# Position's bf16 tiles copied with two batches interleaved before they are stored, and the far numbers moved in the order of ACT and PE

## The diff under test

A new buffer `tiled` holds every part with the two batches' runs of 64 positions side by side. After each part DVE makes two copies (q and k, 128 x 1024 bf16 each) from `parts` to `tiled`, and SP stores two tensors per part out of `tiled`, in runs of 256 bytes, where it stored four out of `parts`, in runs of 128 bytes. ACT copies part 0 ahead of the far numbers where it copied it behind them; PE computes the far matmuls ahead of those of v. The layout in DRAM is unchanged.

```diff
+        tiled = sb("tiled", [P, 2, 3, 2, TOK // HQ, 2, HQ], BF16)
...
-        STORES = 3 * 6 + 2
+        STORES = 3 * 4 + 2
...
-                        for tiles, first in (("q_tiles", 0), ("k_tiles", 2)):
-                            for half in range(2):
-                                dst = scratch[tiles][part, par * TOK // HK:(par + 1) * TOK // HK, :, :, bass.ds(g // 2 * 2 + half, 1)]
-                                sp.dma_start(dst.rearrange("t d h g s -> (d h) (t g) s"),
-                                             parts[:, par, part, first + half, :].rearrange("p (t s) -> p t s", s=HK)
-                                             ).then_inc(stored[par], 16)
+                        sp.wait_ge(part_tiled, g * 3 + part + 1)
+                        for i, tiles in enumerate(("q_tiles", "k_tiles")):
+                            dst = scratch[tiles][part, par * TOK // HK:(par + 1) * TOK // HK, :, :, bass.ds(g // 2 * 2, 2)]
+                            sp.dma_start(dst.rearrange("t d h g s -> (d h) t (g s)"),
+                                         tiled[:, par, part, i].rearrange("p t a s -> p t (a s)")).then_inc(stored[par], 16)
...
+                def tile_part(g, par, part):
+                    if part == 0:
+                        dve.wait_ge(stored[par], START + g // 2 * STORES * 16)
+                    for i in range(2):
+                        ins = nc.vector.tensor_copy(tiled[:, par, part, i].rearrange("p t a s -> p a t s"),
+                                                    parts[:, par, part, 2 * i:2 * i + 2].rearrange("p a (t s) -> p a t s", s=HQ))
+                    ins.then_inc(part_tiled, 1)
...
                     nc.vector.tensor_tensor(rest[:, :], qk32[:, :], parts[:, par, 0].rearrange("p a t -> p (a t)"),
                                             ALU.subtract).then_inc(rest1, 1)
+                    tile_part(g, par, 0)
                     dve.wait_ge(v_psum, g + 1)
...
                     nc.vector.tensor_tensor(parts[:, par, 2].rearrange("p a t -> p (a t)"), rest[:, :],
                                             parts[:, par, 1].rearrange("p a t -> p (a t)"), ALU.subtract).then_inc(part3, 1)
+                    tile_part(g, par, 1)
+                    dve.wait_ge(part3, g + 1)
+                    tile_part(g, par, 2)
...
-                    wait_count(pe, v_ready, g)
-                    for t in range(TT):
-                        for c in range(DC):
-                            ins = nc.tensor.matmul(psV[:, t, :], xT[:, par, c, t * P:(t + 1) * P], wv[:, c, :],
-                                                   start=c == 0, stop=c == DC - 1)
-                    ins.then_inc(v_psum, 1)
                     pe.wait_ge(qk32_ready, g * 4 + 4)
                     for half in range(2):
                         first = ((1 - par) * 2 + half) * TOK + par * (TOK - FAR_W)
                         ins = nc.tensor.matmul(psQK[0:HG, half, 0:FAR_W], far_w[:, :], qk32[:, first:first + FAR_W], start=True, stop=True)
                     ins.then_inc(far_psum, 1)
+                    wait_count(pe, v_ready, g)
+                    for t in range(TT):
+                        for c in range(DC):
+                            ins = nc.tensor.matmul(psV[:, t, :], xT[:, par, c, t * P:(t + 1) * P], wv[:, c, :],
+                                                   start=c == 0, stop=c == DC - 1)
+                    ins.then_inc(v_psum, 1)
...
+                    act.wait_ge(qk32_ready, g * 4 + 4)
+                    act.wait_ge(stored[par], START + g // 2 * STORES * 16)
+                    nc.scalar.activation(parts[:, par, 0].rearrange("p a t -> p (a t)"), qk32[:, :], ACT.Copy).then_inc(part1, 1)
                     act.wait_ge(far_psum, g + 1)
                     wait_count(act, far_step, g * 4)
                     nc.scalar.activation(far32[:, :, :], psQK[0:HG, 0:2, 0:FAR_W], ACT.Copy, scale=(4.0, -1.0)[par]).then_inc(far_copied, 1)
-                    act.wait_ge(qk32_ready, g * 4 + 4)
-                    act.wait_ge(stored[par], START + g // 2 * STORES * 16)
-                    nc.scalar.activation(parts[:, par, 0].rearrange("p a t -> p (a t)"), qk32[:, :], ACT.Copy).then_inc(part1, 1)
```

More of the change, by code:

```diff
@@ L158, in project @@
         qk32_ready, part1, rest1, part2, part3 = (sem(n) for n in ("qk32_ready", "part1", "rest1", "part2", "part3"))
-        v_ready = sem("v_ready")
+        v_ready, part_tiled = sem("v_ready"), sem("part_tiled")
         far_psum, far_copied, far_step = sem("far_psum"), sem("far_copied"), sem("far_step")
@@ L346, in group @@
                         transpose_x(g + 1, 1 - par)
+                    pe.wait_ge(qk32_ready, g * 4 + 4)
+                    for half in range(2):
+                        first = ((1 - par) * 2 + half) * TOK + par * (TOK - FAR_W)
+                        ins = nc.tensor.matmul(psQK[0:HG, half, 0:FAR_W], far_w[:, :], qk32[:, first:first + FAR_W], start=True, stop=True)
+                    ins.then_inc(far_psum, 1)
                     wait_count(pe, v_ready, g)
@@ L352, in group @@
                     ins.then_inc(v_psum, 1)
[L353 to L357, removed]
                 pe.wait_ge(weights_in, 8 * 16)
```

## The program it belongs to

```python
q = (hidden_states @ Wq.T + bq).reshape(B, S, HEADS, HEAD_DIM)
k = (hidden_states @ Wk.T + bk).reshape(B, S, HEADS, HEAD_DIM)
v = (hidden_states @ Wv.T + bv).reshape(B, S, HEADS, HEAD_DIM)
scores = jnp.einsum('bqhd,bkhd->bhqk', q, k) / math.sqrt(HEAD_DIM)
distance = pos_q[:, None] - pos_q[None, :]
pos_emb = dist_emb[MAX_POS - 1 + distance]
scores = scores + jnp.einsum('bqhd,qkd->bhqk', q, pos_emb)
scores = scores + jnp.einsum('bkhd,qkd->bhqk', k, pos_emb)
probs = jax.nn.softmax(scores, axis=-1)
ctx = jnp.einsum('bhqk,bkhd->bqhd', probs, v)
...
x = x + _L0_attn_ref(_layernorm(x, axis=-1), ...)
x = x + _L0_ffn_ref(_layernorm(x, axis=-1), ...)
```

## Baseline

| what | value |
|---|---|
| time before, median of 3 runs | 5089.81 us (5087.62 to 5093.93) |
| profiled execution, its own time | 5086.67 us |
| its span | 5085.0 us |
| busy over the span | PE 89%, DVE 71%, ACT 60%, POOL 13% |
| last store issued in `project`, L192 | 400.56 us |
| first load of `position` issued, L463 | 405.12 us |
| last part 2 of `project` computed, L315 | 385.21 + 2.56 us |
| 120 to 200 us: busy PE, DVE, ACT, POOL | 55.24, 30.75, 26.10, 24.37 us of 80 |
| 120 to 200 us: granted clock of PE, DMA share, GB/s | 0.79, 0.76, 175 |

### Its profile

One profiled execution on the slowest core, in us unless ns is written; L12 is line 12 of the kernel. 1 busy time (PEld: TensorE's weight loads), 2 busy tenths in 40 slices (PEclk: granted clock), 3 DMA queues, 4 the chain that ended last, 5 costly groups with the idle time before them and its releaser, 6 DMA issues. The chain is left out here.

```text
span 5085.0 us, 125880 instructions
## 1 busy us (share of the span) xinstructions
PE 4505.1 (89%) x45504; PEld 3505.3 (69%) x45504; DVE 3611.4 (71%) x6042; ACT 3049.4 (60%) x3888; POOL 671.1 (13%) x1047
## 2 busy tenths in 40 slices
PE   6666999999899897999999999999999986888774
PEld 3336999999899896666666666666666654555553
DVE  4444777777677676999999999999999963344433
ACT  3334666666566564888888888888888851222221
POOL 2332101101110110000000000000000001132343
PEclk8776887888788786999999999999999988999987
DMA  6779999999999999888888888888888884244455
GB/s 163 175 180 304 384 385 385 383 387 377 380 374 390 377 379 342 256 258 257 255 266 252 263 257 260 255 264 254 261 255 264 251 260 165 95 150 137 146 167 177
DMA packets 1051060, 1371.32 MB, mean 270 GB/s; under 512 B 286980, under 2 KB 875396, under 8 KB 1043084
## 3 DMA queue, kind: packets, MB, share of 16 engines
q1 hardware_dynamic: 1023948, 1216.07, 72.8%
q0 software_dynamic: 26880, 152.09, 9.3%
HBM read 737.07 MB, written 630.52 MB: 269 GB/s over the span
## 5 line engine op out<-in xcount | busy, mean ns | idle before, releaser
L569 DVE TENSOR_TENSOR z<-q_ps,units 128x1024 f32<-128x1024 f32 x928 | 1128.5, 1224 | 478.0 <-PE q_ps L498 175.6
L848 DVE CUSTOM_DVE_ANT_1 scores<-qk_ps,a_z 128x1024 f32<-128x1024 f32 x1024 | 1253.9, 1225 | 203.2 <-PE qk_ps L726 175.4
L530 ACT ACTIVATE units<-k_ps 128x1024 f32<-128x1024 f32 x928 | 976.5, 1059 | 612.8 <-PE k_ps L512 412.8
L805 ACT ACTIVATE probs<-scores,minus_max 128x1024 f32<-128x1024 f32 x1024 | 1172.5, 1145 | 47.1 <-DVE minus_max L848 47.1
L745 PE MATMUL pt_ps<-a_ident,probs 128*128 128x128 f32 x8192 | 1100.2, 277 | 1.3 <-ACT probs_t L812 0.8
L745 PEld LDWEIGHTS pt_ps<-a_ident,probs 128*128 128x128 f32 x8192 | 893.3, 142 | 161.4 <-issue 156.6
L498 PE MATMUL q_ps<-falling,queries 96*128 96x128 bf16 x7424 | 869.1, 273 | 123.3 <-DVE z L569 122.1
L512 PE MATMUL k_ps<-rising,keys 96*128 96x128 bf16 x7424 | 861.1, 273 | 43.1 <-DMA keys<-k_tiles_all 39.0
L498 PEld LDWEIGHTS q_ps<-falling,queries 96*128 96x128 bf16 x7424 | 781.6, 193 | 147.3 <-DVE z L569 131.2
L512 PEld LDWEIGHTS k_ps<-rising,keys 96*128 96x128 bf16 x7424 | 786.0, 193 | 46.6 <-issue 43.1
L812 ACT ACTIVATE probs_t<-pt_ps 128x512 f32<-128x512 f32 x1024 | 609.2, 595 | 287.1 <-PE pt_ps L745 287.1
(11 more groups left out here) (119 smaller groups left out, 3108.2 us busy)
## 6 DMA issues: line engine op xcount, KB each, us to landing
z_all<-z SPq DMA_DIRECT2D x928, 512.0 KB, 9.4
a_z<-z_all SPq DMA_DIRECT2D x256, 1024.0 KB, 5.8
a_z<-z_all SPq DMA_DIRECT2D x128, 896.0 KB, 7.6
keys<-k_tiles_all POOLq DMA_DIRECT2D x324, 256.0 KB, 7.4
a_z<-z_all SPq DMA_DIRECT2D x128, 640.0 KB, 7.2
queries<-q_tiles_all POOLq DMA_DIRECT2D x96, 256.0 KB, 8.6
q_rows<-q_rows_all SPq DMA_DIRECT2D x768, 32.0 KB
k_rows<-k_rows_all SPq DMA_DIRECT2D x768, 32.0 KB
```

Of the source, the lines that this page charges most:

```text
L530: nc.scalar.activation(to, k_ps[step % 2].rearrange("p a c -> p (a c)").rearrange("p (k r q) -> p r q k", q=QS, r=STEPS), ACT.Copy).then_i ...
L569: nc.vector.tensor_tensor(z[step % SLOTS].rearrange("p q (c k) -> p q c k", k=QS), q_ps[step % 2].rearrange("p a (q c k) -> p (a q) c k", ...
L805: nc.scalar.activation(probs[t % 2][:, :], scores[t % GT][:, :], ACT.Exp, scale=-1.0, bias=minus_max[:, t % GT:t % GT + 1]).then_inc(exp_d ...
L848: nc.vector.tensor_tensor_reduce(out=scores[t % GT].rearrange("p (k j) -> p k j", j=P), in0=qk_ps[t % 2].rearrange("p a k -> p (a k)").rea ...
```

## Timing with the edit

Faster: a run takes 1.0% less time than it did.

The changed kernel takes 5038.4 us (median of 4 runs, 5036.9 to 5042.2), against 5091.9 us for the kernel before (here the median of 4 runs, 5087.6 to 5096.1): a ratio of 0.9896, 95% interval 0.9879 to 0.9913, or 53.5 us less. The profiled execution has a span of 5036.0 us.

What follows compares the result with a forecast made beforehand. A ring through all engines was taken to bound `project`, no engine being full. Quick copies summed to -72 us (67 over fifteen periods, 5 at the stage's end), slow ones to -37; taken as -67, giving 5023 us, between 4997 and 5058.

Steps and rivals of the forecast that it cites:

- the ring: In `project`, dependences through all engines set the period; v's matmuls and far numbers leave, so part 0 starts 6.6 us earlier.
- The period of 19.4 us: A group of `project`, 23.9 us before, falls to 19.4 with DVE copies of 0.45 us, or 21.8 with 0.85.
- the 3.2 us of rest: DVE's rest was given its earlier duration, 3.2 us, and so ends at 196.9 in the new order.
- the 2.65 us of part 2: DVE's part 2 was given its earlier duration, 2.65 us, and so ends at 201.7.
- v's addition wait for v's matmuls: v's matmuls end near 197.8, and v's addition on DVE (1.2 us) holds part 2 back to about 199.0.
- The sum: Over `project`: -72 us with the quick copy, -37 us with the slow one, taken as -67 us.
- The 5 us for six stores fewer: At the end of `project`, SP's issues trail part 2 by 13 us; six fewer give some 5 us back.
- DMA not binding: Transfers asked 18 us a group before; with half the tile packets they take less and should just not bind.
- The way to a slower time: DVE's strided copies run at rest's rate, 1.6 us each: period 26.3 us, time 5125 us; slower given chance 0.03.
- The order on PE: On PE, v's matmuls (5.70 us) go behind the far ones, leaving the ring together with the far numbers.

## Looking back

### Why the prediction was right, and where its terms were off

The main cause: the gain is the new order, and the copies with the merged stores take part of it back. `project` treats 16 groups in a ring of dependences through all engines, and before the change the matmuls of v (5.7 us), the far matmuls (1.5 us) and the far copy (0.8 us) stood in that ring, ahead of part 0. With ACT copying part 0 first and PE computing the far numbers before v, and nothing else changed, the kernel took 5023.0 us against 5094.3 us, 71 us less. With the copies and merged stores and the old order it took 5120.3 us against the same 5094.3, 26 us more. With both it took 5038.4 us against 5091.9, 53.5 us less and 15 us more than with the order alone.

**What sets the period.** The prediction named the ring and said part 0 would follow the copy of xT directly, 6.6 us earlier. Shown: part 0 starts 7.4 us after the layer norm's statistics where it took 14.2 us, 6.8 us earlier.

**The period of 19.4 us, with 0.45 us for each of DVE's six copies.** This is the term that was mis-sized: 20.4 us were measured. The four copies behind part 2 took 0.41 us each, as estimated. The Trainium skill, page "VectorE: DVE Perf Modes", section "The perf-mode tier table", puts bf16 copies within SBUF in the fastest class, four elements a cycle, with 693 ns for 2048 elements; the 411 ns for 1024 columns of this trace fit it. But the two copies of part 0 took 1.05 and 1.89 us, and part 2 took 3.60 us where 2.65 were assumed. The forecast carried one duration for each operation to a place with other neighbours: the 3.2 us of rest and the 2.65 us of part 2 were already durations with POOL's four far steps (those that cut the far numbers into bf16 parts) beside them, and the new order moved POOL's steps from rest onto the copies and part 2. Rest itself came down to 2.29 us. One step of the path was wrong too: the forecast had v's addition wait for v's matmuls at the 5.7 us of before, and they took 3.7 us and were done 1.9 us ahead of the copies (177.13 and 179.08), so that the copies held the addition back. From part 0's start to part 2's end the forecast had 10.0 us, and it took 11.7 us; the four copies behind part 2 and the way back to part 0 were shorter than forecast by 0.5 and 0.2 us; that is the 1 us.

**That it was POOL** was tested: with the four far steps cut from 384 columns to 8, and the other far numbers left out, the two copies of part 0 together took 0.81 us where they had taken 2.86, and part 2 took 2.28 us; the period fell from 20.4 to 17.05 us and the time from 5038.4 to 4989.2 us. Of these 3.4 us a group, 2.5 us are DVE's own path and 0.9 us are PE's transposes of the normalised x, which then ran at a granted clock of 1.00 in place of 0.50 (1.09 us against 1.97). The Trainium skill, page "SBUF — State Buffer", section "Who interferes with whom", states that a DVE instruction in a two-port mode, or one with two SBUF inputs beside a GpSimd instruction that reads SBUF, and the GpSimd instruction exclude each other, whichever was first. The ends of the instructions agree: part 2 ended 2.14 us behind the end of POOL's last step, which is close to the 2.28 us that it takes with no POOL step beside it. v's addition, beside a POOL step and with one input in PSUM, took 1.21 us in both kernels.

**The sum.** 67 us for fifteen periods and 5 us for the end of the stage, 72 us, were taken as 67 without a reason; 53.6 us came. Fourteen periods gave 3.4 us each (47 us) in place of 4.5; the fifteenth, which holds no layer norm, gave nothing (12.9 us before, 13.0 us after), and the first group gave 3.7 us. The 5 us for six stores fewer came: the last store was issued 12.8 us behind the end of the last part 2 before (400.56 and 387.77) and 7.8 us behind it after:

```profile
335.74 3.48 DVE L324 TENSOR_TENSOR parts<-rest,parts 128x2048 bf16<-128x2048 f32 x1
346.98 1.01 SPq L192 DMA_DIRECT2D far_q<-far_parts  x1
```

From part 0 to the end of part 2, where two copies now stand, the last group took 2.1 us longer, so that the end of the stage gave 2.9 us in all.

**DMA not binding.** Right for the change: 0.70 busy, 14.3 us a group. It would have bound without the merged stores: with the order alone the engines were 0.99 busy, and the period settled at 18.9 us whether POOL's steps were long or short (5023.0 and 5021.1 us). The forecast did not ask this, and so did not see that two halves of one change served different kernels: the merged stores pay only below 18.9 us, and the copies they need keep the kernel above it.

**The way to a slower time**, all six copies at rest's rate, 1.6 us each, did not come; only one copy in six took longer than that, and it had POOL beside it.

**The order on PE** was taken as part of one step with the order on ACT. It has its own worth: with v's matmuls ahead of the far ones again and the rest of the change kept, the kernel took 5060.3 us, 22 us more than with both moves. ACT's part 1 then stood behind a far copy that waited 3.0 us for PE, and POOL's steps fell on the last four copies (3.52 us against 1.42). What PE's move does without ACT's was not measured.

What stays open: whether POOL's steps could be placed where DVE leaves them free, which would take the period toward 17 us with the output whole. That was not tried; the number comes from steps over 8 columns, and 0.9 us of its gain hung on the clock of the transposes.

### What to carry to other kernels

Take the duration of a DVE instruction from a trace together with what POOL did beside it: the same subtraction took 2.28 or 3.60 us by that alone, so when an order changes, ask where POOL's instructions will fall before adding up rows. Before paying for larger store runs with copies, compare the period that the transfers would allow (here 0.76 busy times 23.8 us, so some 18 us; 18.9 us were measured when they bound) with the period of the ring of engines; runs pay only if the first is the longer one. Undo each half of a combined change once: here the half that looked like the main one cost 15 us.

### What the runs showed of the hardware

A POOL instruction on 8 partitions held up a DVE instruction on 128: a copy of 0.41 us took 1.89 us, and in the other direction rest held a POOL cast of 0.81 us for 2.01 us. That it used only 8 partitions gave no relief; cutting it from 384 columns to 8 did.

Two-batch copies of runs of 64 bf16 (128 x 1024) ran at 0.41 us each, and stores in runs of 256 bytes in place of 128 took the transfers of a group from 0.99 x 18.9 = 18.7 us (the order alone) to 14.3 us (the change), 4.4 us for 6144 fewer packets among 16 engines.

PE's granted clock falls in the wait for the layer norm, in which PE does nothing, and the order decides who runs in the slow stretch. In the wait it was 0.68 of full speed on average before and 0.72 after, and at the transposes 0.50, which is 1.2 GHz, in both. First the kernel before (the wait, the transposes, and two windows in v's matmuls), then the changed one (the wait, the transposes, the far matmuls, v's matmuls); the clock is the number ahead of the DMA share:

```profile
182.00:188.50 6.50, 0.00 (x0) 0.00 (x0) 5.25 (x14) 1.78 (x4) 1.03 (x2) 0.68 0.96 209
188.60:190.60 2.00, 1.93 (x9) 1.93 (x10) 0.01 (x1) 0.00 (x0) 0.00 (x0) 0.50 0.95 216
190.60:193.00 2.40, 2.40 (x8) 1.86 (x7) 0.00 (x0) 1.02 (x1) 0.00 (x0) 0.50 0.93 145
193.00:196.00 3.00, 3.00 (x11) 2.29 (x9) 0.00 (x0) 0.00 (x0) 0.00 (x0) 0.73 0.92 282
```

```profile
184.50:189.40 4.90, 0.00 (x0) 0.00 (x0) 3.74 (x15) 0.22 (x1) 1.01 (x1) 0.72 0.72 203
189.50:191.50 2.00, 2.00 (x9) 1.66 (x10) 0.00 (x0) 0.00 (x1) 0.00 (x0) 0.50 0.85 220
191.50:193.80 2.30, 2.30 (x4) 0.27 (x2) 0.00 (x0) 2.30 (x2) 0.00 (x0) 0.56 0.93 299
193.80:197.40 3.60, 3.60 (x18) 3.18 (x18) 3.05 (x2) 1.92 (x3) 2.00 (x1) 1.00 0.84 286
```

v's matmuls took 5.70 us before and 3.72 us after, the far matmuls 1.46 and 2.42 us: the slow stretch moved from the one to the other. Neither of the two ends a wait of DVE in the changed kernel, so by its trace this move cost and gave nothing there. The transposes do stand on the way from the layer norm to part 0. With the short POOL steps PE waited 2.3 us for the layer norm in place of 5.5 us, the transposes were granted 1.00, and they took 1.09 us against 1.97 us.
